# Scan passes two to four: two chains of two images in fp32, a ring of padded lines, scan weights prepared inside other stages

## The diff under test

Passes two to four: the four images become two chains (c = 0, 1) of two images each. Weights and lines are kept in full fp32 (no high and low parts), so that a chain's line takes 5 fp32 matmuls of 128 columns; TensorE goes from chain 0 to chain 1 in turn. VectorE writes each chain's new line once, into one of 4 padded ring buffers that the next matmuls read directly; ScalarE stores the lines from the ring. `scan_weights` is gone as a stage: the first scan's weights are prepared within the expert choice, the second's within the first scan, the third's and fourth's within the second. The first scan itself keeps its arithmetic.

```diff
+def turn_taps(pe, g, i, wn, unit, out):
+    pe.wait_ge(g.taps_loaded, 32 * (i + 1) if i < 2 else 32 * len(W_NAMES))
+    wv = wn.rearrange("o h (c t) -> o t (h c)", t=TAPS)
+    for t in range(TAPS):
+        last = pe.transpose(out[:, t * C:t * C + C], wv[:, t], unit)
+    last.then_inc(g.taps_turned, 1)
+def copy_taps(dve, g, i, turned, at):
+    dst, src = list(tap_pieces(g.T[i][:], turned[:, 0:TAPS * C].rearrange("p (t c) -> p t c", t=TAPS)))[at]
+    dve.wait_ge(g.blank[i], 1)
+    dve.wait_ge(g.taps_turned, i + 1)
+    dve.tensor_copy(dst, src)
...
 # expert_choice
-    SHARE = 6 * N
+    SHARE = 5 * N
...
+                load_taps(sp, g, a, 0, wn)
...
+                act.activation(wf[:], psh[:, 0:TAPS * C].rearrange("p (t c) -> p t c", t=TAPS), ACT.Copy
+                               ).then_inc(taps_copied, 1)
...
+                for hi, src in tap_pieces(g.Thi[:], wf):
+                    act.activation(hi, src, ACT.Copy).then_inc(g.taps_hi, 1)
...
+                for t in (g.yh, g.yl, g.Thi):
+                    pool.memset(t[:].bitcast(F32), 0.0)
...
+                for (hi, src), (lo, _) in zip(tap_pieces(g.Thi[:], wf), tap_pieces(g.Tlo[:], wf)):
+                    pool.tensor_tensor(lo, src, hi.bitcast(F32), ALU.subtract).then_inc(taps_lo, 1)
...
+                turn_taps(pe, g, 0, wn[:], g.ident[0:C, 0:C], psh)
...
 # apply_and_first_scan
+                        if n == FREE:
+                            pe.wait_ge(s["normed"], CHUNKS - 1)
+                            pe.wait_ge(g.unit_ready, 1)
+                            turn_taps(pe, g, 1, wn, unit, banks[0])
...
+                            if FREE + 3 <= n < FREE + 7:
+                                copy_taps(dve, g, 1, banks[0], n - FREE - 3)
...
-def scan_weights(nc, g, a, passes, in_x):
...
 # scan_pass, TensorE
-                def step(k, r):
...
-                    pe.wait_ge(hi_ready, n)
-                    for t in (g.Tlo[i], g.Thi[i]):
+                def convolve(n, u):
+                    for c in range(2):
+                        out = ps[c][:, 0:2 * 64].rearrange("p (b w) -> p b w", b=2)
+                        pe.wait_ge(y_ready[c], n)
                         for d in range(ND):
...
-                    pe.wait_ge(lo_ready, n)
...
+                            last = pe.matmul(out, g.T[i][:, d * P:d * P + P],
+                                             g.ring[(u - 1) % RING][:, images(c), d:d + 64],
+                                             start=(d == 0), stop=(d == ND - 1))
+                        last.then_inc(conv_done[c], 1)
...
 # scan_pass, VectorE
+                    for c in range(2):
+                        conv = ps[c][:, 0:2 * 64].rearrange("p (b w) -> p b w", b=2)
+                        dve.wait_ge(conv_done[c], n)
...
+                        dve.scalar_tensor_tensor(g.ring[n % RING][:, images(c), inner], conv, 0.0, x[:, images(c)],
+                                                 ALU.max, ALU.add).then_inc(y_ready[c], 1)
...
 # scan_pass, ScalarE, passes three and four
                     def store(n):
-                        act.wait_ge(full_ready, n)
-                        act.wait_ge(lo_ready, n + 1)
-                        act.activation(line(*place(n)), xs[n % RING][:], ACT.Copy).then_inc(stored, 1)
+                        for c in range(2):
+                            act.wait_ge(y_ready[1 - c], n + 1)
+                        act.activation(line(*place(n)), g.ring[n % RING][:, :, inner], ACT.Copy).then_inc(stored, 1)
```

More of the change, by code:

```diff
@@ L120, in sb, with right @@
         return self.ctx.enter_context(self.nc.sbuf_tensor(f"{self.phase}_{name}", shape, dt))
+    def right(self, name, shape, dt=F32):
+        return self.ctx.enter_context(self.nc.sbuf_tensor(f"{self.phase}_{name}", shape, dt, side="right"))
     def ps(self, name, shape=(P, 512), dt=F32):
@@ L584, in _, with tap_blocks, tap_pieces, load_taps @@
                         copy_tokens(c - 3)
+W_NAMES = ("w_ud", "w_du", "w_lr", "w_rl")
+def tap_blocks(t, pi):
+    Tv = t.rearrange("p (d po c) -> p d po c", d=ND, po=2)
+    rows = slice(pi * C, pi * C + C)
+    if pi == 0:
+        return [(Tv[rows, 0:5, 0, :], 0, 5), (Tv[rows, 1:5, 1, :], 1, 4)]
+    return [(Tv[rows, 0:4, 0, :], 1, 4), (Tv[rows, 0:5, 1, :], 0, 5)]
+def tap_pieces(t, taps_of):
+    for pi in range(2):
+        for dst, t0, taps in tap_blocks(t, pi):
+            yield dst, taps_of[pi * C:pi * C + C, t0:t0 + 2 * taps - 1:2, :]
+def load_taps(sp, g, a, i, wn):
+    for h in range(2):
+        sp.dma_start(wn[:, h], a[W_NAMES[i]].rearrange("o c t -> o (c t)")).then_inc(g.taps_loaded, 16)
+def turn_taps(pe, g, i, wn, unit, out):
[9 more added lines that the diff above has]
+    dve.tensor_copy(dst, src)
 def choice_constants(g):
@@ L623, in expert_choice @@
         warm = m.sb("warm", [P, 1])
+        wn, wf = m.sb("wn", [C, 2, C * TAPS]), m.sb("wf", [P, TAPS, C])
         psw, psp, pst = (m.ps(n) for n in ("psw", "psp", "pst"))
@@ L630, in expert_choice @@
         hid_s, hid_t, removed, padded_r, shared, mixed = g.setup_sems[2:8]
+        taps_copied, taps_lo, cleared = m.sem("tcp"), m.sem("tlo"), m.sem("clr")
         pair_of = [g.E[:, 0:TOK], g.E[:, TOK + PAD:2 * TOK + PAD]]
@@ L721, in _ @@
                                    accum_out=own[:, p, 16:17]).then_inc(exped, 1)
+                act.wait_ge(g.taps_turned, 1)
+                act.activation(wf[:], psh[:, 0:TAPS * C].rearrange("p (t c) -> p t c", t=TAPS), ACT.Copy
+                               ).then_inc(taps_copied, 1)
+                act.wait_ge(cleared, 1)
+                act.wait_ge(taps_copied, 1)
+                for hi, src in tap_pieces(g.Thi[:], wf):
+                    act.activation(hi, src, ACT.Copy).then_inc(g.taps_hi, 1)
                 act.wait_ge(vln, 1)
@@ L761, in _ @@
                 pool.memset(g.D[:], 0.0).then_inc(padded_r, 1)
+                for t in (g.yh, g.yl, g.Thi):
+                    pool.memset(t[:].bitcast(F32), 0.0)
+                pool.memset(g.Tlo[:].bitcast(F32), 0.0).then_inc(cleared, 1)
                 for p in range(2):
@@ L769, in _ @@
                         ).then_inc(gathered, 16)
+                pool.wait_ge(cleared, 1)
+                pool.wait_ge(gathered, 16 * 2 * K0)
                 pool.wait_ge(pooled_r, 1)
+                pool.wait_ge(g.taps_hi, 4)
+                for (hi, src), (lo, _) in zip(tap_pieces(g.Thi[:], wf), tap_pieces(g.Tlo[:], wf)):
+                    pool.tensor_tensor(lo, src, hi.bitcast(F32), ALU.subtract).then_inc(taps_lo, 1)
+                pool.wait_ge(taps_lo, 4)
                 pool.wait_ge(removed, 1)
@@ L830, in apply_and_first_scan @@
         vv = dl[1]
-        xc = [m.ps(f"xc{u}", (P, 2 * N))[:].rearrange("p (h n) -> p h n", h=2)[:, :, 0:N // 2] for u in range(2)]
+        banks = [m.ps(f"xc{u}", (P, 2 * N)) for u in range(2)]
+        xc = [t[:].rearrange("p (h n) -> p h n", h=2)[:, :, 0:N // 2] for t in banks]
         ps = [m.ps(f"ps{r}") for r in range(2)]
@@ L842, in apply_and_first_scan @@
         inner = slice(2, 2 + 64)
+        spare = Views(g.E, 6 * N)
+        wn, unit = spare.take(2, C * TAPS, parts=C), spare.take(C, parts=C)
+        FREE = 4 * PAIRS - BEHIND
         sq_early = [Xv[:, 0, (b + 1) * HP * WP - N:(b + 1) * HP * WP] for b in range(2)]
@@ L870, in load @@
                     sp.dma_start(buf(n), g.x1s[n:n + 1].rearrange("t p n -> p (t n)")).then_inc(xin[n % B], 16)
-                for sem in g.weight_sems:
-                    sp.sem_clear(sem)
                 for n in range(2):
@@ L880, in _ @@
                     sp.dma_start(g.x2s[n:n + 1].rearrange("t p n -> p (t n)"), buf(n)).then_inc(x2_out[n % B], 16)
+                    if n == CHUNKS - B:
+                        load_taps(sp, g, a, 1, wn)
                 for b in range(B):
@@ L888, in convolve @@
                     pe.wait_ge(s["hi"], n)
-                    for t in (g.Tlo[0], g.Thi[0]):
+                    for t in (g.Tlo, g.Thi):
                         for d in range(ND):
                             pe.matmul(out, t[:, d * P:d * P + P], g.yh[:, :, d:d + 64],
-                                      start=(t is g.Tlo[0] and d == 0), stop=False)
+                                      start=(t is g.Tlo and d == 0), stop=False)
                     pe.wait_ge(s["lo"], n)
                     for d in range(ND):
-                        last = pe.matmul(out, g.Thi[0][:, d * P:d * P + P], g.yl[:, :, d:d + 64],
+                        last = pe.matmul(out, g.Thi[:, d * P:d * P + P], g.yl[:, :, d:d + 64],
                                          start=False, stop=(d == ND - 1))
@@ L969, in _ @@
             def _(pool):
+                pool.memset(g.T[1][:], 0.0).then_inc(g.blank[1], 1)
                 for n in range(CHUNKS):
@@ L1018, in _ @@
                             scan_line(n)
+                            if n == FREE - 4:
+                                dve.wait_ge(s["delta"], CHUNKS - 2)
```

(179 more changed lines are left out.)

## What the kernel has to compute

```python
def _pass_once(x, w, vertical, reverse):
    ...
    def step(carry, xi):
        y = xi + jax.nn.relu(_conv1d(carry, w))   # 9 taps, 64 -> 64 channels
        return (y, y)
    _, ys = lax.scan(step, xs[0], xs[1:])
    ...
x = _pass_once(x, w_ud, vertical=True, reverse=False)
x = _pass_once(x, w_du, vertical=True, reverse=True)
x = _pass_once(x, w_lr, vertical=False, reverse=False)
x = _pass_once(x, w_rl, vertical=False, reverse=True)
```

## Baseline

| | |
|---|---|
| median of 3 runs | 2414.7 us (2413.44 to 2415.73) |
| profiled execution, time | 2413.96 us |
| profiled execution, span | 2412.0 us |
| granted TensorE clock, mean | 0.962 |
| busy: PE / PEld / DVE / ACT / POOL | 85% / 62% / 64% / 43% / 24% |

### Its profile

The page is one execution under the profiler, slowest core; times in us unless marked ns, Lnnn a source line. Parts: engine busy times, 40 slices in busy tenths (PEclk is TensorE's granted clock), DMA queues, the critical chain, the costliest instruction groups (busy, mean ns, idle before and its releaser), DMA issues. The chain is left out here.

```text
span 2412.0 us, 37743 instructions
## 1 busy us (share of the span) xinstructions
PE 2055.5 (85%) x12557; PEld 1488.1 (62%) x12557; DVE 1534.7 (64%) x3033; ACT 1044.2 (43%) x2885; POOL 585.4 (24%) x634
## 2 busy tenths in 40 slices
PE   5999964799999778888788788787886899999999
PEld 2555533477777667777777777677775555555554
DVE  4777778466666544444444444444444799999998
ACT  3666661333333223333344444444443545545451
POOL 3555523122222000000000000000000665566552
PEclk9999985799999989999899999999999899999999
DMA  3955520322222100000000000000000455555543
GB/s 88 236 167 168 165 93 10 104 88 88 88 88 88 37 0 0 0 0 0 3 0 0 0 0 0 0 0 0 0 0 22 119 131 129 134 127 134 129 118 80
DMA packets 176418, 159.05 MB, mean 66 GB/s; under 512 B 25976, under 2 KB 126360, under 8 KB 176280
## 3 DMA queue, kind: packets, MB, share of 16 engines
q1 hardware_dynamic: 175768, 156.91, 23.8%
q0 software_dynamic: 512, 0.53, 0.1%
HBM read 56.72 MB, written 67.11 MB: 51 GB/s over the span
## 5 line engine op out<-in xcount | busy, mean ns | idle before, releaser
L1148 PE MATMUL s_ps<-g_yh,g_Tlo 128*128 128x256 f32 x1905 | 338.0, 309 | 211.4 <-DVE g_yh L1176 195.5
L1148 PEld LDWEIGHTS s_ps<-g_yh,g_Tlo 128*128 128x128 f32 x1905 | 258.1, 191 | 290.2 <-DVE g_yh L1176 273.7
L1222 ACT ACTIVATE g_X<-s_xs 128x256 f32<-128x256 f32 x254 | 177.5, 699 | 385.6 <-DVE g_yl L1166 385.6
L1514 POOL TENSOR_TENSOR g_X<-tm_x,g_X 128x512 f32<-128x512 f32 x64 | 83.5, 1324 | 1058.4 <-DVE tm_m L1594 1058.4
L1176 DVE SCALAR_TENSOR_TENSOR g_yh<-s_ps,s_xs 128x256 fp32r<-128x256 f32 x254 | 108.2, 426 | 357.8 <-PE s_ps L1152 357.8
L1603 DVE TENSOR_TENSOR tm_Z<-tm_pg,tm_nd 128x1024 f32<-128x1024 f32 x256 | 299.1, 1210 | 10.2 <-PE tm_pg L1397 10.1
L1152 PE MATMUL s_ps<-g_yl,g_Thi 128*128 128x256 f32 x1905 | 294.7, 285 | 0.0
L1148 PE MATMUL s_ps<-g_yh,g_Thi 128*128 128x256 f32 x1905 | 293.9, 285 | 0.0
L1152 PEld LDWEIGHTS s_ps<-g_yl,g_Thi 128*128 128x128 f32 x1905 | 259.9, 192 | 0.0
L1148 PEld LDWEIGHTS s_ps<-g_yh,g_Thi 128*128 128x128 f32 x1905 | 256.8, 190 | 0.0
L1409 PE MATMUL tm_po<-tm_Z,g_wexp 128*64 128x512 f32 x1024 | 247.7, 605 | 0.0
(11 more groups left out here) (293 smaller groups left out, 3759.3 us busy)
## 6 DMA issues: line engine op xcount, KB each, us to landing
tm_nd<-tm_nS SPq DMA_DIRECT2D x256, 128.0 KB, 2.3
g_X<-in_x SPq DMA_DIRECT2D x128, 128.0 KB, 2.9
x1s<-g_X SPq DMA_DIRECT2D x64, 256.0 KB, 2.1
x1tok<-g_X SPq DMA_DIRECT2D x64, 256.0 KB, 2.5
tm_x<-x2s SPq DMA_DIRECT2D x64, 256.0 KB, 2.9
y<-tm_yo SPq DMA_DIRECT2D x128, 128.0 KB, 2.5
g_X<-x1s SPq DMA_DIRECT2D x32, 256.0 KB, 2.8
x2s<-g_X SPq DMA_DIRECT2D x32, 256.0 KB, 2.0
```

What stands on the lines that cost most here:

```text
L1148: pe.matmul(out, t[:, d * P:d * P + P], g.yh[:, :, d:d + 64], start=(t is g.Tlo[i] and d == 0), stop=False)
L1222: act.activation(line(*place(n)), xs[n % RING][:], ACT.Copy).then_inc(stored, 1)
```

## Expected

The prediction took the turn taking of TensorE and VectorE in passes two to four as the bound. Savings of 107 us from lines, 24 from preparation and about 9 from the clock made 140 us: 2275 us, range 2225 to 2330.

## Measured

Run time went down by 7.0%.

| | before | after |
|---|---|---|
| median of 4 runs, us | 2415.22 (2413.44 to 2418.12) | 2244.13 (2242.82 to 2244.35) |
| span of the profiled execution, us | 2412.0 | 2242.3 |
| granted TensorE clock, mean | 0.962 | 0.969 |
| busy PE / DVE | 85% / 64% | 94% / 58% |

The ratio is 0.9296, with a 95% interval of 0.9284 to 0.9308: 7.0% faster, 171 us, near the low end of the predicted range.

What follows compares the result with a forecast made beforehand.

Steps and rivals of the forecast that it cites:

- TensorE and VectorE take turns in each of 381 lines, and two chains remove that: Passes two to four: TensorE computes one chain while VectorE works on the other, hiding a wait of at most 0.79 us.
- An fp32 record of 128 columns costs 0.107 to 0.121 us; 2.32 us a line, 107 us in all: Passes two to four: 20 records take 2.14 to 2.42 us, 2.32 taken; saves 0.28 us in each of 381 lines.
- The idle preparation stages are worth 24 us: Before the scans: preparations of 8.8 and 20.2 us vanish as stages; about 5 us return as transposes, copies, expert-choice work.
- 9 us from lines that no longer run at the lower clock: Lines after the idle preparation, where a clock of 0.60 was granted, no longer run slow: about 9 us saved.
- The way to the other side: the weight load does not hide, a record costs 0.16 us: Passes two to four at 128 columns: a line takes 3.2 us, the kernel about 2620 us; slower given 0.07.

## Looking back

### Why the prediction was right

The main cause of the 171 us is that TensorE no longer waits for VectorE in scan passes two to four: it computes one chain of two images while VectorE finishes the other. With this split alone undone the kernel took 2521.75 us in place of 2244.13, a line took 2.95 us in place of 2.24, and TensorE's idle 0.52 us before each line was back. Point by point:

- *TensorE and VectorE take turns in each of 381 lines, and two chains remove that.* Right. A line fell from 2.60 to 2.24 us although TensorE's own work in it rose from about 1.8 to 2.24 us, and TensorE was busy for 269.00 of 269.00 us in a stretch of pass two.
- *An fp32 record of 128 columns costs 0.107 to 0.121 us; 2.32 us a line, 107 us in all.* The mechanism was right and this term was mis-sized. The record took 0.112 us, in the bounds but below the 0.116 taken, and a line 2.233 us (three lines, 1395.25 to 1401.95 us). (2.60 - 2.233) x 381 is 140 us, 33 us more than the 107: this is what puts the time at 2244 us and not at 2275; the other terms together miss by 3 us the other way.
- *The idle preparation stages are worth 24 us.* About right: the two traces show 7.9 + 17.5 = 25.4 us ahead of pass two. With the fp32 preparation of passes two to four as a stage again the kernel took 10.2 us more (2254.34 us), and the stretch ahead of pass two 13.5 us more. Of the rest, 7.9 us lie ahead of the first scan, and 4.0 us are what the stage took less in fp32 than with the high and low parts to be split (422.99 to 419.00 us).
- *9 us from lines that no longer run at the lower clock.* 5.3 us, or about 7.7 without the 2.4 us by which the preparation inside pass two lengthens the passes: they took 16.5 us over 381 lines at 2.60 us before, and 11.2 us over 381 lines at 2.233 us after. The clock was 0.60 in the first 4.2 us of pass two even without the idle stage, then 1.00.
- *The way to the other side: the weight load does not hide, a record costs 0.16 us.* It did not happen, but it was near. With 64 columns in a record instead of 128, the record took 0.213 us at a granted clock of 0.50, no less than the changed kernel's records at that clock (10 in the first 2.20 us of pass two); and with 64 columns of weights in place of 128 a record took 0.108 us at 0.50. So the load of 128 columns of weights sets this record. At 1.00 (200 to 206 us of the kernel before) the mixer's transposes, each with such a load, go by in 0.107 us, and the fp32 record of 128 columns took 0.112 us: by these figures its streaming just covers the load.
- *What the sum did not hold: that TensorE might stay at the lower clock.* In the kernels with fp32 matmuls of 64 columns and with fp32r matmuls of 128 it stayed at 0.50 through all three passes, and a record took 0.213 us. The prediction had no term for this; that the changed kernel went to 1.00 within 4.2 us is luck as far as the prediction goes.

Neither half of the change is faster alone. Fp32 with a single chain took 106 us more than the old kernel, even with the preparation inside. Two chains with the old high and low parts took 3855.3 us: there a line needs 30 weight loads, against 20, and TensorE stayed at the lower clock. Even at the full clock, 30 records of 0.107 us would make a line of 3.2 us, an estimate from the 0.213 us at 0.50; it was not measured. Fp32 with 128 columns a matmul pays because its records, at 0.112 us, are about as long as their loads, and a line has 20 of them in place of 30.

The Trainium skill, page "TensorE: Matmul & The Clock Gate", section "LDWEIGHTS (loading the stationary operand)", gives a weight load as its columns divided by 1.2, in ns; for 128 columns that makes 107 ns, an estimate by that formula. The traces agree at a granted clock of 1.00 (0.107 us for each of the mixer's transposes with its load), and show 0.213 us at 0.50.

### What to carry to other kernels

Where a recurrence makes TensorE and another engine take turns, split its independent part into two chains: it paid here, although TensorE's work per line rose by a quarter (1.81 to 2.24 us), because the other chain's 1.12 us covered the 0.79 us that TensorE had waited or restarted in each line. Before splitting, count the weight loads of the smaller matmuls and compare their time with that of the columns streamed under them: where the loads take longer, they set the time, and a split that doubles their number can cost more than the wait it hides, as it did with two chains in fp32r (3855.3 us). And look at the granted clock after any change to the size of matmuls, for a busy TensorE sat at half of it in two of these kernels.

### What the runs showed of the hardware that was not expected

A TensorE that hardly ever pauses can stay at the lower clock. With fp32 records of 64 columns the granted clock was 0.50 (1.2 GHz) for 1633 us, PE busy for 1628 of them; with fp32r records of 128 columns, 0.50 for 2438 us. In both kernels the clock was 1.00 in the 226 to 231 us before the passes, TensorE last stood still for 3.1 and 9.4 us ahead of them, and the clock did not come back until the mixture (0.96). In the changed kernel TensorE stood still for 2.3 us, ran the first 4.2 us of pass two at 0.60 and then at 1.00, with fp32 records of 128 columns; the old kernel stood still for 9.5 us and then ran its fp32r records of 256 columns at 0.99, the mean of its passes. The length of the stop does not explain the difference: with the preparation put back as a stage TensorE stood still for 4.2 us, longer than the 3.1, and went to 1.00 all the same, as its windows show (us, length, busy us and records of PE, PEld, DVE, ACT, POOL, then clock, DMA share, GB/s):

```profile
840.80:845.00 4.20, 4.17 (x20) 4.17 (x21) 0.43 (x3) 0.00 (x0) 0.00 (x0) 0.52 0.01 2
845.00:850.00 5.00, 5.00 (x48) 5.00 (x47) 1.42 (x5) 1.67 (x4) 0.00 (x0) 1.00 0.02 3
```

Nor do pauses in the work: the changed kernel and the one with 64 columns both began pass two at 0.50 without an idle moment (TensorE busy for 2.20 of 2.20 and 2.19 of 2.20 us), and only the first rose. The two kernels that stayed at 0.50 are those whose records the weight loads set (0.213 us, whatever the columns streamed); that this is the reason is not shown. The page parts on PE and its clock, of the kernel with 64 columns (busy and granted share in tenths, 40 slices of the span):

```profile
PE   6999569999899999999999999999999989999999
...
PEclk9999759999955555555555555555555559999999
```

The Trainium skill, page "TensorE: Matmul & The Clock Gate", section "What's actually happening", says that "the default state is throttled, and activity releases the throttle." These two runs show a busy TensorE whose clock was not released; what in its work made the difference to the changed kernel stays open. The cost was large: at 0.50 a record bound by its load took 0.213 us, twice the 0.107 us of the mixer's transposes at 1.00.
